# State-space block: all first-half rows of B by DMA, own convolution tap by tap, skip product at the second sum

## Chip, cores and metric

The kernel runs on the 8 cores of one Trainium2 chip, in float32 with some products in a split of float32 into two parts. The metric is device time in us of the slowest core. A core's engines are PE (matrix products), DVE (vector), ACT (scalar functions), POOL (GpSimd) and SP, which here only issues DMAs.

## Reference

Four batch elements of 1024 tokens and 128 channels go through four layers: `x += attention(layernorm(x))` with relu weights and 16 heads, `x += experts(layernorm(x))`, `x += state_space(layernorm(x))`, `x += experts(layernorm(x))`. The change lies in the third:

```python
x = resid * lax.rsqrt(jnp.mean(resid * resid, -1, keepdims=True) + EPS) * norm_w
skip = x @ skip_w.T
xe = x @ in_w.T                      # 256 channels
xc = causal_conv_4_taps(xe) + conv_b
xs = silu(xc)
delta = softplus(xs @ wd1.T @ wd2.T + wd2_b)
A = -exp(A_log)                      # 256 x 16
Bm, Cm = xs @ wb.T, xs @ wc.T        # 16 values a token
def step(h, inp):
    h = exp(d_l[:, :, None] * A) * h + (d_l * x_l)[:, :, None] * b_l[:, None, :]
    y_l = einsum('ben,bn->be', h, c_l)
y = (ys + xs * W_D) * silu(skip)
return resid + y @ out_w.T
```

## The kernel before

A pair of cores takes one batch element. Each core owns one half of its tokens (512, the "own" half); for attention and for the state it also needs the other half. The state's 256 channels are two tiles of 128 partitions (`MT` = 2, index `e`), its 16 states are the index `n`, and the 512 tokens of a half lie along the free axis.

The state-space block (`StateSpace`) works in 32 units `(h, n)`. Units 0 to 15 are the first (other) half. Of them only the state at the half's end is wanted, so no scan is needed: with `delta` summed up from the end (`suffix`), ACT makes the decay `exp(neg_a * suffix)` (`decay`, L1391) into one of three PSUM banks, and DVE multiplies it with the feed `dx * B` and adds up along the tokens into `carry` (`shrink`, L1448), once per channel tile. Units 16 to 31 are the own half: DVE scans (`scan`, L1462) with the decay, the feed and the carry of unit n; POOL multiplies the states with C (`multiply_out`, L1329), and PE adds the parts of all n up in PSUM with a product by the identity (L1595, the "sums"). For n = 15 DVE multiplies with C itself (L1466).

A feed is `dx` (both tiles, 1024 columns) times a row of B on all partitions. It is made in one of three ways, by the tables ahead of the class (`FEED_BY`):
- by POOL (`feed_on_pool`, L1181): the row of B comes by DMA from DRAM, broadcast, into one of `ROWS` = 4 places of `b_all`; SP loads the next when POOL has used the one four places back (`next_b`, L1333);
- by DVE (`feed_on_dve`, L1311): PE spreads the row over the partitions with a product of a broadcast column of the identity and `low` into a PSUM bank (`spread_row`, L1501);
- by ACT and PE (own half only): ACT multiplies the transposed `dx` with B's column (`scale_feed`, L1400), two buffers, and PE transposes it back into PSUM (`turn_feed`, L1544).

A feed for unit i needs the place of unit i - 4 in the ring `feed` to be walked (`SSM_RING` = 4). `walked` counts shrinks and scans.

Beside the first 16 units runs the preparation of the own half, in an order set by tables: `AT_DECAY` gives the decay j = 2i + e ahead of which ACT does a stage, `AT_UNIT` the unit ahead of which DVE, POOL or SP does, `FEEDS_AHEAD` the feeds that DVE makes ahead of a unit. The stages: POOL takes the roots (L1072) and a shift (L1358); ACT normalises (`normalise_own`, L1078), PE turns (L1094), ACT copies out (`xT_out`, L1099); PE does the convolution and in-projection in one, 4 products per channel tile, each product two instructions (`convolve`, L1108), after `walked` has reached `CONVOLVE_AT`; ACT loads the table of Silu, takes both tiles out (`channels_out`, L1113) and loads the other table again; PE lowers to B, C and the low rank of delta (L1119), ACT copies that (`low_out`, L1124), SP stores B and C rows to DRAM (`store_bc`, L1129) and reads them back row by row; PE raises (L1140), ACT takes the magnitude (L1147) and softens (L1153, L1155), DVE makes delta (L1161) and `dx` (L1188), PE turns `dx` (L1534) and ACT copies it (`dx_out`, L1427). The skip product (L1583) needs two PSUM banks of the decays, so it stands behind the last decay in PSUM, ahead of the sum of n = `SKIP_AT`.

## Time and profile before

| | us |
|---|---|
| median of 2 runs | 360.51 (354.18 and 366.85) |
| profiled execution | 356.21 |
| span of its slowest core (5) | 354.4 |
| span of its fastest core (6) | 346.7 |
| state-space block on core 5 | 220.9 to 314.4 |
| of it until the first scan | 220.9 to 260.7 |

The time of the profiled execution is that of the whole launch, the span runs from the first to the last instruction of a core. Attention and the first expert layer fill the time until 220.9, the second expert layer that from 314.4. All cores do the same work. They do not exchange data, and each has its own clock record.

### The profile page before, as it was taken

To read this page: it belongs to the slowest core of one execution; us is meant where nothing else is said; L and a number is where in the kernel's file an instruction comes from. 1 tells how busy PE (TensorE), PEld (TensorE's weight loads), DVE (VectorE), ACT (ScalarE), POOL (GpSimd) and SP (SyncE) were. 2 spreads that over 40 slices of the span, in tenths; PEclk is the share of its full clock that TensorE was granted. 3 is DMA by queue.
4 is the path that set the end of the run, shared out by engine and by line. 5 is a ranking of instruction groups with operands and counts; after the bars stand their busy time and mean duration, and the time that the engine had idled before them with its cause. 6 is when DMAs were issued, how large, how long until landed. Compare 5 with 4: busy or idle time off the path is not lost. (4 is left out here: it accounts for less than half of the span.)

```text
span 354.4 us, 4805 instructions; the slowest of 8 cores (346.7 to 354.4 us)
## 1 busy us (share of the span) xinstructions
PE 305.0 (86%) x1563; PEld 150.1 (42%) x1563; DVE 233.6 (66%) x433; ACT 211.6 (60%) x319; POOL 149.1 (42%) x122
## 2 busy tenths in 40 slices
PE   7999958999989988798988995978447999988994
PEld 3522312323323422565765552334124655546671
DVE  5377544678658555388964137884997997856552
ACT  1366735766587788344444164679859999502651
POOL 4069600120022000076438022895759887510652
PEclk9999996999999999999999996789755999999998
DMA  5277565600000000000000004052501433000000
GB/s 134 58 200 182 178 218 182 170 0 2 2 0 0 2 1 3 0 3 0 0 3 0 0 12 116 30 116 70 149 0 64 101 105 89 2 0 1 0 2 30
DMA packets 16730, 19.68 MB, mean 56 GB/s; under 512 B 3521, under 2 KB 9218, under 8 KB 16706
## 3 DMA queue, kind: packets, MB, share of 16 engines
q1 hardware_dynamic: 15842, 18.71, 19.2%
q10 hardware_dynamic: 864, 0.66, 0.9%
q8 instruction: 13, 0.21, 0.2%
q14 instruction: 11, 0.09, 0.1%
HBM read 14.78 MB, written 4.59 MB: 55 GB/s over the span
## 5 line engine op out<-in xcount | busy, mean ns | idle before, releaser
L283 ACT ACTIVATE att_w<-att_scores 128x1024 f32<-128x1024 f32 x76 | 75.8, 1027 | 35.2 <-PE att_scores L444 35.1
L359 DVE TENSOR_SCALAR att_w<-att_scores 128x1024 f32<-128x1024 f32 x52 | 63.7, 1225 | 35.8 <-PE att_scores L444 35.4
L806 POOL TENSOR_TENSOR ffn_hidden_low<-ffn_hidden,ffn_hidden_high 128x512 fp32r<-128x512 f32 x30 | 38.4, 1288 | 87.0 <-ACT ffn_hidden_high L827 86.9
L458 PE MATMUL att_psO<-att_w,att_v_in 128*32 128x512 f32 x512 | 69.2, 613 | 4.2 <-ACT att_oT L290 2.0
L444 PE MATMUL att_scores<-att_q,att_k 32*128 32x512 f32 x256 | 38.9, 504 | 6.7 <-DMA att_q<-att_strips_q 5.3
L444 PEld LDWEIGHTS att_scores<-att_q,att_k 32*128 32x128 f32 x256 | 17.7, 184 | 60.9 <-issue 52.9
L1329 POOL TENSOR_TENSOR ssm_part<-ssm_state,ssm_c_all 128x1024 f32<-128x1024 f32 x15 | 35.4, 2365 | 7.6 <-DVE ssm_state L1462 7.4
L862 DVE TENSOR_TENSOR ffn_silu<-ffn_silu,ffn_psC 128x512 f32<-128x512 f32 x24 | 16.4, 685 | 25.4 <-PE ffn_psC L915 23.4
L820 ACT ACTIVATE ffn_silu<-ffn_psP 128x512 f32<-128x512 f32 x30 | 18.0, 601 | 24.3 <-PE ffn_psP L687 24.1
L1595 PE MATMUL ssm_psX<-ssm_part,ident 128*128 128x512 f32 x60 | 31.6, 625 | 0.0
L1181 POOL TENSOR_TENSOR ssm_feed<-ssm_dx,ssm_b_all 128x1024 f32<-128x1024 f32 x12 | 28.1, 2360 | 8.1 <-DVE ssm_feed L1448 5.7
L827 ACT CAST ffn_hidden_high<-ffn_hidden 128x512 fp32r<-128x512 f32 x30 | 18.6, 620 | 10.8 <-DVE ffn_hidden L867 9.8
L1448 DVE SCALAR_TENSOR_TENSOR ssm_feed<-ssm_psD,ssm_feed 128x512 f32<-128x512 f32 x32 | 20.3, 686 | 6.4 <-ACT ssm_psD L1391 6.3
L867 DVE TENSOR_TENSOR ffn_hidden<-ffn_silu,ffn_psG 128x512 f32<-128x512 f32 x30 | 20.5, 687 | 4.2 <-PE ffn_psG L687 3.4
L1391 ACT ACTIVATE ssm_psD<-ssm_suffix,neg_a 128x512 f32<-128x512 f32 x32 | 20.3, 679 | 4.9 <-PEq L739 3.0
L1544 PEld LDWEIGHTS ssm_psX<-ident,ssm_scaled 128*128 128x128 f32 x104 | 13.8, 150 | 20.9 <-issue 12.1
L1400 ACT ACTIVATE ssm_scaled<-ssm_dx_turned,ssm_b_columns 128x256 f32<-128x256 f32 x52 | 22.1, 495 | 0.5 <-PE ssm_psX L1544 0.5
L1544 PE MATMUL ssm_psX<-ident,ssm_scaled 128*128 128x128 f32 x104 | 16.6, 287 | 6.0 <-ACT ssm_scaled L1400 6.0
L458 PEld LDWEIGHTS att_psO<-att_w,att_v_in 128*32 128x32 f32 x512 | 10.6, 109 | 23.1 <-issue 16.3
L1462 DVE TENSOR_TENSOR_SCAN ssm_state<-ssm_suffix,ssm_carry,ssm_psX 128x512 f32<-128x512 f32 x14 | 17.8, 1277 | 2.1 <-PE ssm_psX L1544 1.7
L687 PE MATMUL ffn_psP<-ffn_xnT_high,w_high 128*128 128x512 f32 x30 | 15.4, 514 | 4.1 <-DVE ffn_hidden L867 2.8
L1462 DVE TENSOR_TENSOR_SCAN ssm_state<-ssm_dx,ssm_carry,ssm_psX 128x512 f32<-128x512 f32 x12 | 15.4, 1280 | 2.6 <-PE ssm_psX L1544 2.4
(245 smaller groups left out, 521.9 us busy)
## 6 DMA issues: line engine op xcount, KB each, us to landing
ssm_c_all<-bc_rows SPq DMA_DIRECT2D x16, 256.0 KB, 3.3
ssm_b_all<-bc_rows SPq DMA_DIRECT2D x12, 256.0 KB, 3.8
att_strips_k<-att_two_terms SPq DMA_DIRECT2D x8, 256.0 KB, 4.1
att_strips_q<-att_two_terms SPq DMA_DIRECT2D x8, 256.0 KB, 5.0
w<-in_fc SPq DMA_DIRECT2D x1, 1024.0 KB, 9.2
att_q<-att_strips_q SPq DMA_DIRECT2D x1, 1024.0 KB, 7.2
att_k<-att_strips_k SPq DMA_DIRECT2D x1, 768.0 KB, 7.4
x<-in_x SPq DMA_DIRECT2D x2, 256.0 KB, 4.2
```

Of the source, the lines that this page charges most:

```text
L283: act.activation(w[:, u % W_RING], scores[u % RING][:, :].rearrange("p (h q) -> p h q", h=2), ACT.Relu, scale=SCALE).then_inc(act_relu, 1)
L359: dve.tensor_scalar(w[:, u % W_RING], scores[u % RING][:, :].rearrange("p (h q) -> p h q", h=2), SCALE, 0.0, ALU.mult, ALU.max).then_inc(d ...
L444: mm = pe.matmul(scores[u % RING][:, j * HALF:(j + 1) * HALF], qk["k"][r, g, kt * P:(kt + 1) * P], qk["q"][r, g, halves[half]], start=True ...
L458: mm = pe.matmul(psO[j * STRIP:(j + 1) * STRIP, :], v_in[:, kt, (g * HG + j) * VW:(g * HG + j) * VW + STRIP], w[:, (2 * m + j // 2) % W_RI ...
L806: pool.tensor_tensor(hidden_low[:, n % RING_H], hidden[:, n % RING_H], hidden_high[:, n % RING_H].bitcast(F32), ALU.subtract).then_inc(low ...
L867: dve.tensor_tensor(hidden[:, n % RING_H], silu[:, s % 2], psG[s % 2][:, :], ALU.mult).then_inc(hidden_ready, 1)
L1181: pool.tensor_tensor(self.feed[:, i % SSM_RING], self.dx[:, :, cols], b, ALU.mult).then_inc(self.pool_feed, 1)
L1329: pool.tensor_tensor(part_place(n), state[:, OWN_AT[n] % SSM_RING], c, ALU.mult).then_inc(pool_out, 1)
L1400: ins = act.mul(scaled[:, place % 2, t], dx_turned[:, t], b_columns[:, t, n:n + 1])
L1462: dve.tensor_tensor_scan(state[:, i % SSM_RING, e], decay_place(i, e)[0], made, carry[:, n, e:e + 1], ALU.mult, ALU.add).then_inc(walked, 1)
L1544: mm = pe.transpose(psF[e][:, t * P:(t + 1) * P], scaled[:, place % 2, t, e * P:(e + 1) * P], k.ident[:, :])
L1595: mm = pe.matmul(psY[e][:, :], k.ident[:, :], part_place(n)[:, e], start=False, stop=(n == MN - 1))
```

## The change

1. `FEED_ON_DVE` is units 0, 1, 3, 5, 7, 10 and 16 (before 0, 1, 3, 7, 11, 16 and 18), `FEED_ON_ACT` units 18 to 31 (before 19 to 31); POOL has the others, ten of the first half and unit 17.
2. The rows of B for all 16 units of the first half and unit 17 come by DMA, in one ring of four (`ROW_UNITS`), and DVE's feeds of the first half read them in SBUF. SP loads row i when feed i - 4 is done, and stores the own rows ahead of the load of unit 14's row (before: of unit 15's). The five spreads by PE and the four warming products are gone; the spread of unit 16 stays.
3. The own convolution goes tap by tap, both channel tiles in turn, the taps after units 0, 2, 4 and 6 are walked (before: tile 0 after unit 0, tile 1 after unit 5).
4. ACT's stages move: normalising ahead of decay 2 (3), turning xT out directly behind it (5), channels 16 (15), low_out 17 (16), magnitude 20 (19), softening 24 (21), columns 26 (22), dx_out 33 (34). DVE makes delta ahead of unit 12 (14), POOL the residual ahead of unit 20 (18).
5. The skip product stands ahead of the second sum (n = 1, before n = 10).

```diff
-FEED_ON_DVE = {0, 1, 3, 7, 11} | {OWN + n for n in (0, 2)}
-FEED_ON_ACT = {OWN + n for n in range(3, MN)}
+FEED_ON_DVE = {0, 1, 3, 5, 7, 10} | {OWN}
+FEED_ON_ACT = {OWN + n for n in range(2, MN)}
...
+ROW_UNITS = [i for i in range(len(UNITS)) if i < OWN or FEED_BY[i] == "pool"]
...
-FEEDS_AHEAD = {0: (0, 1), 1: (3,), 6: (7,), 9: (11,), 15: (16,)}
+FEEDS_AHEAD = {0: (0, 1, 3), 3: (5,), 7: (7,), 8: (10,), 15: (16,)}
...
-SKIP_AT = 10
+SKIP_AT = 1
...
-AT_DECAY = dict(normalise=3, xT_out=5, channels_out=15, low_out=16, magnitude=19, soften=21, columns=22, dx_out=34)
+AT_DECAY = dict(normalise=2, xT_out=2, channels_out=16, low_out=17, magnitude=20, soften=24, columns=26, dx_out=33)
-CONVOLVE_AT = 1, 6
-AT_UNIT = dict(make_delta=14, feed_own=15, store=10, residual=18)
+CONVOLVE_AT = 1, 3, 5, 7
+AT_UNIT = dict(make_delta=12, feed_own=15, store=14, residual=20)
...
+    def convolve_tap(self, pe, h, t, psC):
+        pe.wait_ge(self.k.made_ready, MC)
+        pe.wait_ge(self.xT_ready, h + 1)
+        pe.wait_ge(self.halo_ready, h + 1)
+        first = PAD + 1 - MC + t
+        for e in range(MT):
+            mm = pe.matmul(psC[e][:, :], self.k.conv_w[:, t, e * P:(e + 1) * P], self.xT[:, h, first:first + HALF], start=(t == 0), stop=(t == MC - 1))
+            if t == MC - 1:
+                mm.then_inc(self.conv_done, 1)
...
-                bank, count = spread_of(i)
-                dve.wait_ge(spread_done, count)
-                b = bank[:, :].unsqueeze(1).broadcast_to([P, MT, HALF])
+                if i < OWN:
+                    place = ROW_UNITS.index(i)
+                    dve.wait_ge(self.b_loaded[place % ROWS], (place // ROWS + 1) * 16)
+                    row = self.b_all[:, place % ROWS]
+                else:
+                    dve.wait_ge(spread_done, OWN_SPREADS.index(UNITS[i][1]) + 1)
+                    row = psB[:, :]
+                b = row.unsqueeze(1).broadcast_to([P, MT, HALF])
...
-                    sp.wait_ge(pool_feed, place - ROWS + 1)
-                    self.load_b(sp, POOL_FEEDS[place])
+                    wait_feed(sp, ROW_UNITS[place - ROWS])
+                    self.load_b(sp, ROW_UNITS[place])
```

The first instructions of DVE's units, before (`ssm_psX` holds a spread row, `ssm_psD` a decay):

```order
L1311 TENSOR_TENSOR ssm_feed<-ssm_dx,ssm_psX 128x1024 [waits ssm_spread_done,ssm_dx_ready] x2
L1448 SCALAR_TENSOR_TENSOR ssm_feed,ssm_carry<-ssm_psD,ssm_feed 128x512 [waits ssm_decay_ready,ssm_dve_feed]
L1448 SCALAR_TENSOR_TENSOR ssm_feed,ssm_carry<-ssm_psD,ssm_feed 128x512 [waits ssm_decay_ready]
L1311 TENSOR_TENSOR ssm_feed<-ssm_dx,ssm_psX 128x1024 [waits ssm_spread_done,ssm_dx_ready]
L1448 SCALAR_TENSOR_TENSOR ssm_feed,ssm_carry<-ssm_psD,ssm_feed 128x512 [waits ssm_decay_ready,ssm_dve_feed]
```

and now (`ssm_b_all` holds the rows that came by DMA):

```order
L1314 TENSOR_TENSOR ssm_feed<-ssm_dx,ssm_b_all 128x1024 [waits ssm_b_loaded0,ssm_dx_ready]
L1314 TENSOR_TENSOR ssm_feed<-ssm_dx,ssm_b_all 128x1024 [waits ssm_b_loaded1,ssm_dx_ready]
L1314 TENSOR_TENSOR ssm_feed<-ssm_dx,ssm_b_all 128x1024 [waits ssm_b_loaded3,ssm_dx_ready]
L1451 SCALAR_TENSOR_TENSOR ssm_feed,ssm_carry<-ssm_psD,ssm_feed 128x512 [waits ssm_decay_ready,ssm_dve_feed]
L1451 SCALAR_TENSOR_TENSOR ssm_feed,ssm_carry<-ssm_psD,ssm_feed 128x512 [waits ssm_decay_ready]
```

The feed of unit 3 moved ahead of the first shrink, and the second operand from PSUM to SBUF.

PE from the start of the own turn until it lowers, before:

```order
L1094 MATMUL ssm_psX<-ident,ssm_xr 128x128 x3
L1501 MATMUL ssm_psX<-low,ident 128x512 [waits ssm_dve_feed]
L1108 MATMUL ssm_psX<-ssm_xT,conv_w 128x512 [waits ssm_xT_ready,ssm_halo_ready,made_ready,ssm_walked]
L1108 MATMUL ssm_psX<-ssm_xT,conv_w 128x512 x3
L1108 MATMUL ssm_psX<-ssm_xT,conv_w 128x512 [waits ssm_xT_ready,ssm_halo_ready,made_ready,ssm_walked]
L1108 MATMUL ssm_psX<-ssm_xT,conv_w 128x512 x3
L1119 MATMUL ssm_psX<-ssm_xs,w_low 96x512 [waits ssm_xs_ready] x2
```

and now:

```order
L1091 MATMUL ssm_psX<-ident,ssm_xr 128x128 x3
L1115 MATMUL ssm_psX<-ssm_xT,conv_w 128x512 [waits ssm_xT_ready,ssm_halo_ready,made_ready,ssm_walked]
L1115 MATMUL ssm_psX<-ssm_xT,conv_w 128x512
L1115 MATMUL ssm_psX<-ssm_xT,conv_w 128x512 [waits ssm_xT_ready,ssm_halo_ready,made_ready,ssm_walked]
L1115 MATMUL ssm_psX<-ssm_xT,conv_w 128x512
L1115 MATMUL ssm_psX<-ssm_xT,conv_w 128x512 [waits ssm_xT_ready,ssm_halo_ready,made_ready,ssm_walked]
L1115 MATMUL ssm_psX<-ssm_xT,conv_w 128x512
L1115 MATMUL ssm_psX<-ssm_xT,conv_w 128x512 [waits ssm_xT_ready,ssm_halo_ready,made_ready,ssm_walked]
L1115 MATMUL ssm_psX<-ssm_xT,conv_w 128x512
L1127 MATMUL ssm_psX<-ssm_xs,w_low 96x512 [waits ssm_xs_ready] x2
```

Two runs of four products became four runs of two, each with its own wait for `walked`.

PE at the first sums (L1579, before L1595) of the own half, now (L1537 are the transposes of the scaled feeds, four a channel tile, in pairs of rows):

```order
L1537 MATMUL ssm_psX<-ident,ssm_scaled 128x128 [waits ssm_walked,ssm_own_ready]
L1537 MATMUL ssm_psX<-ident,ssm_scaled 128x128 x3
L1579 MATMUL ssm_psX<-ssm_part,ident 128x512 [waits ssm_pool_out]
L1537 MATMUL ssm_psX<-ident,ssm_scaled 128x128 [waits ssm_walked,ssm_own_ready]
L1537 MATMUL ssm_psX<-ident,ssm_scaled 128x128 x3
L1579 MATMUL ssm_psX<-ssm_part,ident 128x512
L1567 MATMUL ssm_psD<-ssm_xT,skip_w 128x512 [waits ssm_walked,ssm_dve_feed]
L1567 MATMUL ssm_psD<-ssm_xT,skip_w 128x512
```

where before it was:

```order
L1544 MATMUL ssm_psX<-ident,ssm_scaled 128x128 [waits ssm_own_ready]
L1544 MATMUL ssm_psX<-ident,ssm_scaled 128x128 x3
L1595 MATMUL ssm_psX<-ssm_part,ident 128x512 [waits ssm_pool_out]
L1595 MATMUL ssm_psX<-ssm_part,ident 128x512
L1544 MATMUL ssm_psX<-ident,ssm_scaled 128x128 [waits ssm_walked,ssm_own_ready]
L1544 MATMUL ssm_psX<-ident,ssm_scaled 128x128 x3
L1595 MATMUL ssm_psX<-ssm_part,ident 128x512 [waits ssm_pool_out]
```

The two skip products stand behind the first sum now, and the transposes of one more unit stand ahead of it.

## Rows read from the trace of the kernel before

**Rows 1.** Spans and granted clock of two cores, all of the execution.

```profile
core 1: 352.5 us, clock 0.947
...
core 5: 354.4 us, clock 0.939
```

**Rows 2.** Busy time by stage, core 5: length, engines, clock, DMA share, GB/s.

```profile
220.90:260.70 39.80, 29.36 (x73) 13.70 (x74) 31.15 (x86) 31.00 (x49) 29.86 (x14) 0.80 0.33 81
260.70:314.40 53.70, 46.84 (x190) 26.37 (x188) 46.47 (x39) 43.04 (x88) 38.37 (x20) 0.88 0.21 60
```

**Rows 3.** Groups of instructions by form, 220 to 260.7, core 5: busy, mean, idle.

```profile
L1181 POOL TENSOR_TENSOR ssm_feed<-ssm_dx,ssm_b_all 128x1024 f32<-128x1024 f32 x12 | 28.1, 2360 | 8.1 <-DVE ssm_feed L1448 5.7 <-issue 2.4
L1448 DVE SCALAR_TENSOR_TENSOR ssm_feed<-ssm_psD,ssm_feed 128x512 f32<-128x512 f32 x32 | 20.3, 686 | 6.4 <-ACT ssm_psD L1391 6.3
...
L1311 DVE TENSOR_TENSOR ssm_feed<-ssm_dx,ssm_psX 128x1024 f32<-128x1024 f32 x6 | 7.3, 1219 | 2.2 <-PE ssm_psX L1501 2.1
```

**Rows 4.** Timeline of DVE, 237 to 260.8, core 5: start, duration, instruction, idle before.

```profile
242.81 0.69 DVE L1448 SCALAR_TENSOR_TENSOR ssm_feed<-ssm_psD,ssm_feed 128x512 f32<-128x512 f32 x1 [5.25 <-ACT ssm_psD L1391]
...
246.38 1.22 DVE L1311 TENSOR_TENSOR ssm_feed<-ssm_dx,ssm_psX 128x1024 f32<-128x1024 f32 x1 [1.10 <-PE ssm_psX L1501]
247.52 0.68 DVE L1448 SCALAR_TENSOR_TENSOR ssm_feed<-ssm_psD,ssm_feed 128x512 f32<-128x512 f32 x1
...
248.13 0.69 DVE L1448 SCALAR_TENSOR_TENSOR ssm_feed<-ssm_psD,ssm_feed 128x512 f32<-128x512 f32 x1
```

**Rows 5.** Timeline of ACT, 234.5 to 247, core 5.

```profile
235.42 1.28 ACT L1410 ACT_TABLE_LOAD   x1
...
240.08 0.69 ACT L1113 ACTIVATE ssm_xs<-ssm_psX,conv_b 128x512 f32<-128x512 f32 x1 [2.68 <-PE ssm_psX L1108]
...
242.08 0.69 ACT L1391 ACTIVATE ssm_psD<-ssm_suffix,neg_a 128x512 f32<-128x512 f32 x1
```

**Rows 6.** Timeline of PE, 220 to 244, core 5: the two convolutions.

```profile
229.00 3.67 PE L1108 MATMUL ssm_psX<-ssm_xT,conv_w 128*128 128x512 f32 x8 [0.65 <-ACT ssm_xT L1099]
234.65 5.40 PE L1108 MATMUL ssm_psX<-ssm_xT,conv_w 128*128 128x512 f32 x8 [1.97 <-DVE ssm_feed L1448]
```

**Rows 7.** Busy time in steps of 1 us, core 5 (the 0.50 is the clock).

```profile
236.00:237.00 1.00, 1.00 (x3) 0.40 (x2) 1.00 (x5) 0.99 (x2) 1.00 (x2) 0.50 0.81 160
```

**Rows 8.** DVE's waits ahead of writes to the feeds, core 1.

```profile
  ACT ssm_psD L1391: 4.5, 3
```

**Rows 9.** Timeline of PE, own half, core 5.

```profile
269.74 3.62 PE L1595 MATMUL ssm_psX<-ssm_part,ident 128*128 128x512 f32 x4
273.15 0.79 PE L1544 MATMUL ssm_psX<-ident,ssm_scaled 128*128 128x128 f32 x4
...
296.70 1.88 PE L1583 MATMUL ssm_psD<-ssm_xT,skip_w 128*128 128x512 f32 x4
...
303.60 0.60 PE L1544 MATMUL ssm_psX<-ident,ssm_scaled 128*128 128x128 f32 x4
```

**Rows 10.** Timeline of DVE, own half, core 5.

```profile
274.08 2.58 DVE L1462 TENSOR_TENSOR_SCAN ssm_state<-ssm_dx,ssm_carry,ssm_psX 128x512 f32<-128x512 f32 x2 [2.43 <-PE ssm_psX L1544]
...
299.15 2.58 DVE L1462 TENSOR_TENSOR_SCAN ssm_state<-ssm_suffix,ssm_carry,ssm_psX 128x512 f32<-128x512 f32 x2 [1.73 <-PE ssm_psX L1544]
```

**Rows 11.** Timeline of ACT, own half, core 5.

```profile
266.22 1.70 ACT L1400 ACTIVATE ssm_scaled<-ssm_dx_turned,ssm_b_columns 128x256 f32<-128x256 f32 x4
...
269.05 1.70 ACT L1400 ACTIVATE ssm_scaled<-ssm_dx_turned,ssm_b_columns 128x256 f32<-128x256 f32 x4
```

**Rows 12.** Rows of B by DMA, core 5: time from issue to landing.

```profile
DMA to landing us min/median/max: 3.0/3.8/8.8
```

**Rows 13.** Timeline of POOL and DVE, end of the own half, core 5.

```profile
304.40 2.36 POOL L1329 TENSOR_TENSOR ssm_part<-ssm_state,ssm_c_all 128x1024 f32<-128x1024 f32 x1 [0.23 <-DVE ssm_state L1462]
...
305.65 1.65 DVE L1466 TENSOR_TENSOR ssm_soft<-ssm_state,ssm_c_all 128x512 f32<-128x512 f32 x1
...
308.53 0.69 DVE L1466 TENSOR_TENSOR ssm_soft<-ssm_state,ssm_c_all 128x512 f32<-128x512 f32 x1
```

51 lines of the change are left out of this document (12 added, 39 removed).

## Prediction

> **What bounds the kernel now.** I read the spans of the cores first, then the busy time by stage, then the groups of instructions of the stage that the change touches, then the timeline of each engine there, and last the granted clock in steps of 1 us. All numbers are of core 5, the slowest (354.4 us), unless another is named [rows 1]. The profiled execution took 356.21 us, so 1.8 us lie around its span; the two timed runs are 354.18 and 366.85, median 360.51. My sum is made against 356.21, which lies near the lower of the two.
>
> The change lies in the state-space block, 220.9 to 314.4. In its early half (units 0 to 15, until the first scan at 260.7) no engine is full: DVE is busy 31.15 of 39.8 us, ACT 31.00, POOL 29.86 and PE 29.36 [rows 2]. DVE sets the pace: the 32 shrinks need the decays in order, and DVE sits idle 6.4 us ahead of shrinks and 2.2 us ahead of its feeds, together 8.6 [rows 3]. The largest piece is one hole of 5.25 us [rows 4]. Behind it ACT, after a table load, waits 2.68 us for the second convolution and brings the next decay only at 242.08 [rows 5]. That convolution took 5.40 us where the first took 3.67 [rows 6], since the granted clock was at its lower level (0.50, 1.2 GHz) in the us after 236 [rows 7]; PE had been idle for 1.97 us ahead of it. On core 1 the same decay waits are 4.5 us, not 6.3 [rows 8]: the cores differ in this hole.
>
> In the own half (units 16 to 31, 260.7 to 314.4) PE is the bound once it runs: from 273.15 it goes without a pause, nine units to 296.70, 2.6 us each (per channel tile the transposes, 0.43, and one sum, 0.86). The skip product of 1.88 us (1.73 of them new in the row) stands in that run at 296.70 [rows 9], and DVE waits 1.73 us at 299.15 for what stands behind it [rows 10]. Ahead of that, DVE waits 2.43 us at 274.08, because PE began at the lower clock. ACT is close behind as a bound: its scaled products and decays take 2.83 us a unit (266.22 to 269.05) [rows 11], against PE's 2.6.
>
> **The early half, step by step.** A shrink follows the last at 0.61, a DVE feed takes 1.14 (246.38 to 247.52) [rows 4].
> (a) The five PE spreads and the four warming products go. DVE's waits for PE go with them: -2.2. Rows come by DMA instead: they land 3.8 us after issue in the median [rows 12], and are asked for when the feed four units earlier is done. Four units are at least 8 shrinks, 4.9 us, so the DMA is hidden; a row that lands late costs what it is late. SP is free for it, but the store of the own rows now stands ahead of the loads of units 14 and 15; I expect the store at 243.4 and the POOL feed of 14 at 250.1, so that is hidden too.
> (b) Feeds on DVE ahead of the first scan are 7, not 6: +1.14.
> (c) ACT normalises after two decays, not three, and turns out xT at once. PE's turn waits for it alone. Shrinks 0 and 1 end at about 227.5, decay 2 comes at 229.5: +2.0 idle.
> (d) The convolution runs in four taps of 4 instructions after units 0, 2, 4 and 6. At full clock a tap is 1.73 us, at half 3.4. The last tap starts at 238.1 and ends at 239.9. ACT does table load 1.28, two outputs of 0.69, table load 1.28, and decay 16 is there at 242.75. DVE meanwhile has feed 7, two shrinks, feed 10: with the wait under (f) it is done at 242.75 as well. The hole of 5.25 is gone: idle 0.1.
> (e) Magnitude now stands ahead of decay 20 (+1.05 idle), softening (1.05 and 1.06, 2.1 together) ahead of decay 24 with delta made at unit 12 (+1.45 idle).
> (f) A price that no row shows for this very form: a DVE feed now reads dx and B both from SBUF, beside POOL feeds that do so too. Nearest rows: the last C product on DVE, SBUF times SBUF of 128x512, took 1.65 us while POOL's product was under way (304.40 to 306.76) and 0.69 with POOL idle; POOL's own took its usual 2.36 [rows 13]. So a DVE feed that starts inside a POOL feed ends about one DVE feed after it. The bounds are 0 and a whole POOL feed (2.36, [rows 3]) for each of six feeds. Walking both queues, feed 3 waits 0.3, feeds 5 and 7 nothing (POOL is between two), feed 10 waits 1.1: +1.4. Below nothing the cost can't be, as the operands are as many.
> The Trainium skill, SBUF — State Buffer, "Who interferes with whom", says that a DVE instruction with two SBUF inputs contends with a GpSimd instruction that reads SBUF, and whoever issues first has the port for the whole instruction. By that rule, POOL too would be blocked where DVE comes first: then the small shift product that ACT waits for comes 0.6 later, which speaks against the change; the trace agrees for DVE (1.65 against 0.69) and no row of it shows POOL held up.
> Sum: before 8.6 idle; after 1.14 + 2.0 + 0.1 + 2.5 + 1.4 = 7.1, and 0.2 for small shifts: 7.3. The first scan comes at 259.4 instead of 260.7: -1.3.
> On core 1 the hole was 1.8 smaller [rows 8], so there the same sum gives +0.5.
>
> **The own half.** Unit 18 is now fed by ACT and PE (14 such units, not 13); one spread and one DVE feed (1.11 to 1.19) go. Both turned copies of dx come right after PE's turn, since they stand ahead of decay 33. ACT's first scaled product then starts at 262.1, not 266.22 [rows 11]. PE: two turns of unit 18 at the lower clock until 265.7, wait for unit 19 to 266.9, turn, sum, turn, sum until 272.1 (at the lower clock a turn is 0.86, a sum 1.72), then the skip product, 1.73 or 3.43, then unit 20. Before, unit 20's turn was at 273.15. With the clock back at about 272 it is 273.8: +0.6. After that ACT is the chain: its double buffer needs unit 20 turned (1.8 later), then nine units of 2.83, then 1.8, so unit 31 is turned 29.1 us after unit 20: 302.9. Before it was 303.60 [rows 9], with PE's run of 30.3 us, skip product included. Net -0.7 at the end of the chain; what follows (sums, gate, output) is unchanged. The bounds: 300.7 (-2.9), if only ACT's chain from 262.1 counts, and +1.0, if the whole skip product runs at the lower clock. I take the middle, since PE's run before was at the lower clock at 269.74, with 3.62 us for two sums, and at the higher one soon after 273.15 [rows 9].
>
> So the early gain of 1.3 is partly lost at the low clock, and core 5 gains 0.7. Core 1, at 352.5 now, gains nothing or loses 0.5. The slowest core is then near 353.7, and the time 353.7 + 1.8 = 355.5.
>
> **Rivals.**
> - *DVE and POOL collide (slower).* If feeds 3, 5, 7 and 10 each wait for a whole POOL feed (4 x 2.36 = 9.4) and only ACT's gap of 3.9 hides any of it, 9.4 - 3.9 - 1.4 (counted) = 4.1 more: 359.6. For it: the 1.65 against 0.69. Against it: POOL waits itself for shrinks between feeds (5.7 us idle), so DVE often comes first. It decides the sign from about three full waits on.
> - *PE stays at the lower clock (slower).* The fourth tap at half clock delays decay 16 by 1.7, the skip product at half clock costs 1.7 more: 355.5 + 3.1 = 358.6. The block's head has PE idle longer, the spreads and warming products being gone. For it: the mean granted clock is 0.80 in the early half and 0.88 in the next stage [rows 2], and 0.50 after 236 [rows 7]. Against it: taps keep PE at work more than half of the time.
> - *Every stall goes (faster).* Only ACT's chain counts, -2.9 on core 5 and some 2.2 on the slowest: 353.3. For it: the idle time is there. Against it: (c) and (e) put new waits in.
> - *The rows come late.* One row landing after the longest time seen, 8.8 [rows 12], against 4.9 from asking to use, costs 3.9 less what DVE has still to do, some 2.5: 358. Against it: the DMA share of the early half is 0.33 [rows 2].
>
> **How the numbers follow.** Forecast 0.42, collision 0.18, low clock 0.14, every stall goes 0.20, late rows 0.06. The likeliest is 355.5. All cases lie within 2% of 356.2 (349.1 to 363.3), which is about what a measurement of this kernel tells from no change. The price under (f) can go to six whole feeds, and collision with a low clock gives 363: 0.06 slower. Faster by 2% would need 7 of the 8.6 + 4.2 us of idle time to go with nothing new in its place: 0.03. The range 351.0 to 361.5 leaves the tails of both and the scatter between executions.
>
> **What would show it.** In the changed profile: no wait of DVE above 1.5 us before the first scan; DVE feeds between 1.1 and 2.5 us, the long ones overlapping POOL feeds; decay 2 as the first wait; the first scan some 38.5 us after the block's start on every core, with less difference between the cores than now. In the own half PE's wait for ACT's scaled products late in the run. Wrong would be: DVE feeds that never lengthen beside POOL, a remaining wait of ACT for the convolution above 1 us, or an own half shorter by 2 us or more.

## The result, and the profile after

The changed kernel takes 357.25 us in the median of 12 runs (355.78 to 383.97), the kernel before on the same chip 355.76 (11 runs). In some executions of either kernel one half of the chip shows a lower granted clock and the time is longer (up to 367 and 384 us here); the medians take these in and the ratio leaves them out. The ratio is 1.0065 with a 95% interval of 1.0042 to 1.0088: slower by 0.65%, some 2.3 us, where 0.7 us less had been forecast. It is inside 2%, which counts as no change, but the interval lies wholly above 1.

The spans of three cores of the profiled execution (356.66 us), to be held against [rows 1]:

```profile
core 1: 354.1 us, clock 0.936
...
core 5: 352.5 us, clock 0.935
...
core 7: 354.9 us, clock 0.932
```

Core 5, on which the prediction's sum was made, is shorter (354.4 to 352.5); core 1 is longer, and core 7, at 349.2 us before, is now the slowest. So the sum was made on a core that doesn't stand for the eight, as the table of all cores below shows.

Busy time of the two stages of core 5, columns as in [rows 2]: stretch, length, busy PE, PEld, DVE, ACT, POOL, clock, DMA share, GB/s.

```profile
220.00:259.40 39.40, 22.95 (x58) 10.31 (x58) 33.37 (x87) 31.93 (x51) 30.97 (x13) 0.72 0.45 115
259.40:312.00 52.60, 47.12 (x196) 27.12 (x196) 45.32 (x38) 43.58 (x90) 38.40 (x20) 0.94 0.22 61
```

The early half is 39.4 us against 39.8, the own half 52.6 against 53.7 [rows 2]. On core 5 that is a gain of 1.5, so what the others lose doesn't show in these sums. Where time is lost shows at the head of the block. Two small products of GpSimd stand there, `roots` (a power, 128x8) and `shift`; ScalarE needs both to normalise. Core 5 before, from the instruction of VectorE that masks the four halo columns (`ssm_xT<-ssm_xT,keep`, the "halo instruction", from which I count):

```profile
222.43 0.22 DVE L1470 TENSOR_SCALAR ssm_xT<-ssm_xT,keep 128x4 f32<-128x4 f32 x1
...
222.60 1.64 POOL L1072 TENSOR_TENSOR ssm_roots<-ssm_squares,minus_half 128x8 f32<-128x8 f32 x1 [6.13 <-DVE ssm_neg_mean L1066]
...
224.32 0.20 POOL L1358 TENSOR_TENSOR ssm_shift<-ssm_neg_mean,ssm_roots 128x4 f32<-128x4 f32 x1
...
224.55 1.66 ACT L1078 ACTIVATE ssm_xr<-x,ssm_shift,ssm_roots 128x128 f32<-128x128 f32 x4 [1.71 <-POOL ssm_shift L1358]
```

and now, all engines:

```profile
221.49 0.22 DVE L1473 TENSOR_SCALAR ssm_xT<-ssm_xT,keep 128x4 f32<-128x4 f32 x1
221.62 3.50 DVE L1314 TENSOR_TENSOR ssm_feed<-ssm_dx,ssm_b_all 128x1024 f32<-128x1024 f32 x3
221.66 2.67 POOL L1069 TENSOR_TENSOR ssm_roots<-ssm_squares,minus_half 128x8 f32<-128x8 f32 x1 [6.13 <-DVE ssm_neg_mean L1063]
...
224.41 0.76 POOL L1361 TENSOR_TENSOR ssm_shift<-ssm_neg_mean,ssm_roots 128x4 f32<-128x4 f32 x1
...
225.21 1.66 ACT L1075 ACTIVATE ssm_xr<-x,ssm_shift,ssm_roots 128x128 f32<-128x128 f32 x4 [3.92 <-POOL ssm_shift L1361]
...
227.01 1.09 PE L1091 MATMUL ssm_psX<-ident,ssm_xr 128*128 128x128 f32 x4 [8.84 <-ACT ssm_xr L1075]
...
229.51 0.69 DVE L1451 SCALAR_TENSOR_TENSOR ssm_feed<-ssm_psD,ssm_feed 128x512 f32<-128x512 f32 x1 [3.18 <-ACT ssm_psD L1394]
```

VectorE's first three feeds run without a gap, 3.50 us. GpSimd's `roots` starts 0.04 us after the first of them starts and takes 2.67 us; on all eight cores before it took 1.64. The shift product takes 0.76, before 0.20. ScalarE waits 3.92 us for it and normalises 3.7 us behind the halo instruction (now DVE L1473) where it was 2.1. Decay 2 follows the turned rows, and VectorE stands idle for 3.18 us. GpSimd, ScalarE and the shrink of decay 2 on core 1:

```profile
221.84 4.94 POOL L1069 TENSOR_TENSOR ssm_roots<-ssm_squares,minus_half 128x8 f32<-128x8 f32 x1 [6.13 <-DVE ssm_neg_mean L1063]
...
227.09 1.65 ACT L1075 ACTIVATE ssm_xr<-x,ssm_shift,ssm_roots 128x128 f32<-128x128 f32 x4 [5.63 <-POOL ssm_shift L1361]
...
231.38 0.69 DVE L1451 SCALAR_TENSOR_TENSOR ssm_feed<-ssm_psD,ssm_feed 128x512 f32<-128x512 f32 x1 [4.87 <-ACT ssm_psD L1394]
```

Here `roots` takes 4.94 us. The excesses, 1.03 and 3.30, are two feeds apart (2 x 1.14): it looks as if GpSimd got in behind the first feed on seven cores and behind the third on core 1. Before, VectorE's feeds read their row of B from PSUM and had no such effect.

Groups by form of core 5 up to the first scan (columns as in [rows 3]: busy, mean ns | idle before, and what ended it):

```profile
L1189 POOL TENSOR_TENSOR ssm_feed<-ssm_dx,ssm_b_all 128x1024 f32<-128x1024 f32 x11 | 27.6, 2524 | 6.7 <-DMA ssm_b_all<-bc_rows 3.4 <-DVE ssm_dx L1196 2.3 <-DVE ssm_feed L1451 1.0
L1451 DVE SCALAR_TENSOR_TENSOR ssm_feed<-ssm_psD,ssm_feed 128x512 f32<-128x512 f32 x32 | 20.3, 686 | 4.6 <-ACT ssm_psD L1394 4.4
...
L1314 DVE TENSOR_TENSOR ssm_feed<-ssm_dx,ssm_b_all 128x1024 f32<-128x1024 f32 x6 | 8.3, 1408 | 0.0
```

VectorE no longer waits for its rows (2.2 us before, 0.0 now), its idle ahead of shrinks is 4.6 and not 6.4, but a feed takes 1408 ns in the mean, not 1219, and one of GpSimd's 2524, not 2360. New is GpSimd's wait for rows by DMA, 3.4 us here and 1.2 to 7.3 on the other cores; before there was none. On the stretch of the old hole [rows 4, 5]:

```profile
237.99 1.53 DVE L1314 TENSOR_TENSOR ssm_feed<-ssm_dx,ssm_b_all 128x1024 f32<-128x1024 f32 x1
...
240.78 2.04 DVE L1314 TENSOR_TENSOR ssm_feed<-ssm_dx,ssm_b_all 128x1024 f32<-128x1024 f32 x1
...
243.98 0.69 DVE L1451 SCALAR_TENSOR_TENSOR ssm_feed<-ssm_psD,ssm_feed 128x512 f32<-128x512 f32 x1 [0.33 <-ACT ssm_psD L1394]
...
246.85 0.69 DVE L1451 SCALAR_TENSOR_TENSOR ssm_feed<-ssm_psD,ssm_feed 128x512 f32<-128x512 f32 x1 [0.88 <-ACT ssm_psD L1394]
...
250.70 1.29 DVE L1169 SCALAR_TENSOR_TENSOR ssm_delta<-ssm_psX,ssm_soft 128x512 f32<-128x512 f32 x2 [1.31 <-ACT ssm_soft L1163]
...
242.15 0.69 ACT L1394 ACTIVATE ssm_psD<-ssm_suffix,neg_a 128x512 f32<-128x512 f32 x1
```

Two feeds stand where VectorE stood idle for 5.25 us, and the waits left are 0.33, 0.88 and, at the softening, 1.31.

I read three lengths off every core's timeline: from the halo instruction to the first scan ("early"), from there to the first closing addition (`x<-x,ssm_psD`, "own"), and the rest. Means of eight cores, one profiled execution each, in us; "span" is the mean span of a core over all compared runs of a kernel, which scatters less than the slowest core does (standard error 0.1 to 0.4).

| kernel | early (least to most) | own | rest | span | ratio to before, 95% |
|---|---|---|---|---|---|
| before | 37.4 (36.6 to 38.3) | 51.7 | 41.6 | 350.2 to 350.5 | 1 |
| changed | 38.8 (37.9 to 40.4) | 51.2 | 41.9 | 352.5 | 1.0065 (1.0042 to 1.0088) |
| changed, again | 40.3 (38.2 to 42.0) | 51.4 | 42.0 | 352.8 | 1.0047 (1.0022 to 1.0071) |
| 1 first rows from PSUM | 37.3 (36.5 to 38.6) | 51.4 | 41.8 | 350.0 | 1.0015 (0.9998 to 1.0033) |
| 2 first feeds apart | 39.4 (39.2 to 40.1) | 50.9 | 42.1 | 352.4 | 1.0081 (1.0058 to 1.0103) |
| 3 normalisation back | 37.3 (36.6 to 38.7) | 51.6 | 41.7 | 350.5 | 1.0040 (1.0017 to 1.0062) |
| 4 rows alone | 38.4 (37.0 to 39.8) | 51.7 | 41.8 | 351.2 | 1.0041 (1.0020 to 1.0062) |
| 5 taps alone | 38.5 (38.1 to 39.0) | 51.7 | 42.0 | 351.8 | 1.0053 (1.0035 to 1.0071) |
| 6 taps, normalisation back | 38.3 (37.8 to 38.8) | 51.4 | 42.1 | 351.2 | 1.0028 (1.0010 to 1.0046) |
| 7 feeds out of the hole | 41.9 (40.7 to 43.0) | 51.1 | 41.9 | 353.9 | 1.0130 (1.0109 to 1.0151) |
| 8 halves, not taps | 39.1 (38.4 to 40.5) | 51.2 | 41.9 | 352.2 | 1.0084 (1.0061 to 1.0106) |
| 9 all rows from PSUM | 38.9 (38.1 to 40.0) | 51.3 | 41.8 | 352.1 | 1.0073 (1.0053 to 1.0093) |
| 10 ... skip at 10, spread early | 37.7 (37.2 to 39.0) | 51.1 | 41.7 | 350.9 | 1.0031 (1.0011 to 1.0051) |
| 11 skip at 10 | 39.3 (38.3 to 40.6) | 50.9 | 41.8 | 351.8 | 1.0084 (1.0067 to 1.0101) |
| 12 = 1 and 11 | 37.2 (36.5 to 37.7) | 51.1 | 41.6 | 350.2 | 1.0011 (0.9987 to 1.0035) |
| 13 = 12, spread early | 37.4 (36.6 to 38.8) | 51.2 | 41.7 | 349.9 | 0.9966 (0.9937 to 0.9996) |
| 14 own part alone | 37.2 (36.8 to 37.6) | 51.3 | 42.0 | 350.9 | 0.9971 (0.9939 to 1.0003) |
| 15 ring of three | 40.0 (38.3 to 41.2) | 51.1 | 41.9 | 353.4 | 1.0108 (1.0071 to 1.0146) |
| 16 hole filled, rows from PSUM | 35.1 (34.8 to 35.4) | 50.7 | 42.5 | 348.0 | 0.9896 (0.9867 to 0.9926) |
| 17 = 16 with halves | 35.7 (35.3 to 35.9) | 50.7 | 42.4 | 348.6 | 0.9949 (0.9931 to 0.9967) |

The two profiled executions of the changed kernel differ by 1.5 us in the mean of "early" (38.8 and 40.3). So a difference of less than 1.5 us against the changed kernel needs the columns of spans and ratios to bear it out.

Runs 13, 14, 16 and the second run of the changed kernel shared a chip session in which the kernel before itself was at 355.25 and not 354.1 in the median, while its mean core was at 350.5 as always; their ratios flatter them by up to 0.3%, and for them the column of spans is the better guide.

### The profile page after: what moved, and what is told of

It is laid out like the page before. It is cut to its first block and busy times, and to the rows that moved or that the text cites. A ratio compares the mean times of both kernels' runs of the same rounds, so it can differ in the third digit from the quotient of the medians.

```text
span 354.9 us, 4802 instructions; the slowest of 8 cores (347.8 to 354.9 us)
## 1 busy us (share of the span) xinstructions
PE 299.1 (84%) x1555; PEld 148.5 (42%) x1555; DVE 234.4 (66%) x433; ACT 212.7 (60%) x323; POOL 150.4 (42%) x121
## 5 line engine op out<-in xcount | busy, mean ns | idle before, releaser
L359 DVE TENSOR_SCALAR att_w<-att_scores 128x1024 f32<-128x1024 f32 x52 | 63.7, 1224 | 35.8 <-PE att_scores L444 35.3
L806 POOL TENSOR_TENSOR ffn_hidden_low<-ffn_hidden,ffn_hidden_high 128x512 fp32r<-128x512 f32 x30 | 38.4, 1287 | 88.4 <-ACT ffn_hidden_high L827 88.3
L444 PE MATMUL att_scores<-att_q,att_k 32*128 32x512 f32 x256 | 38.9, 504 | 6.9 <-DMA att_q<-att_strips_q 5.4
L444 PEld LDWEIGHTS att_scores<-att_q,att_k 32*128 32x128 f32 x256 | 17.7, 184 | 60.9 <-issue 52.6
L1579 PE MATMUL ssm_psX<-ssm_part,ident 128*128 128x512 f32 x60 | 31.3, 614 | 0.0
L1403 ACT ACTIVATE ssm_scaled<-ssm_dx_turned,ssm_b_columns 128x256 f32<-128x256 f32 x56 | 23.7, 496 | 1.5 <-PE ssm_psX L1537 1.5
L1537 PE MATMUL ssm_psX<-ident,ssm_scaled 128*128 128x128 f32 x112 | 18.7, 296 | 6.4 <-ACT ssm_scaled L1403 6.4
L1537 PEld LDWEIGHTS ssm_psX<-ident,ssm_scaled 128*128 128x128 f32 x112 | 14.9, 153 | 21.7 <-issue 11.1
L1465 DVE TENSOR_TENSOR_SCAN ssm_state<-ssm_dx,ssm_carry,ssm_psX 128x512 f32<-128x512 f32 x14 | 17.9, 1279 | 2.2 <-PE ssm_psX L1537 1.7
```

The source lines that it names most:

```text
L359: dve.tensor_scalar(w[:, u % W_RING], scores[u % RING][:, :].rearrange("p (h q) -> p h q", h=2), SCALE, 0.0, ALU.mult, ALU.max).then_inc(d ...
L444: mm = pe.matmul(scores[u % RING][:, j * HALF:(j + 1) * HALF], qk["k"][r, g, kt * P:(kt + 1) * P], qk["q"][r, g, halves[half]], start=True ...
L806: pool.tensor_tensor(hidden_low[:, n % RING_H], hidden[:, n % RING_H], hidden_high[:, n % RING_H].bitcast(F32), ALU.subtract).then_inc(low ...
L1403: ins = act.mul(scaled[:, place % 2, t], dx_turned[:, t], b_columns[:, t, n:n + 1])
L1465: dve.tensor_tensor_scan(state[:, i % SSM_RING, e], decay_place(i, e)[0], made, carry[:, n, e:e + 1], ALU.mult, ALU.add).then_inc(walked, 1)
L1537: mm = pe.transpose(psF[e][:, t * P:(t + 1) * P], scaled[:, place % 2, t, e * P:(e + 1) * P], k.ident[:, :])
```

## Experiments

**Is it the feeds out of SBUF at the head (1 to 4)?** Run 1 gives VectorE's feeds 0 and 1 their rows from PSUM again (and two spreads by TensorE with them) and leaves the DMA rows, the order and the places as changed.

```diff
                     row = self.b_all[:, place % ROWS]
+                    if i < 2:
+                        dve.wait_ge(spread_done, i + 1)
+                        row = psX[4 - i][:, :]
...
+                for i in range(2):
+                    spread_row(MR + UNITS[i][1], 0, psX[4 - i])
                 self.turn(pe, own, psT)
```

> The changed kernel, with one thing put back: VectorE reads the rows of B for units 0 and 1 from PSUM banks that TensorE's spreads fill (the rows still come by DMA as well, and unit 3's is still read from SBUF). Theory (port): the three feeds that VectorE runs back to back out of SBUF at the head of the block hold up GpSimd's roots (2.67 us on seven cores and 4.94 on core 1, against 1.64 before) and its shift product (0.76 against 0.20), and with them the normalisation and decay 2. Then roots takes 1.64 and the shift 0.20 here, the normalisation starts about 1.6 us earlier after the halo instruction (2.1 us behind it, not 3.7), decay 2's wait falls from 3.2 us to about 0.6 (VectorE also waits about 1.0 for the two spreads), and the first scan starts about 36.3 us behind the halo instruction, not 37.9 to 39.6: the whole 1.6 to 3 us shorter than the changed kernel, 354.3 to 355.7. Rival (clock): it is the low TensorE clock without the warming products (turn 1.09 us against 0.60, taps 0.85 each): roots would stay at 2.67 and the first scan move by 0.5 at most. Rival (order): the normalisation ahead of decay 2 costs it whatever GpSimd does: first scan at 37.9 still.

Timeline of GpSimd and ScalarE at the head, core 5 of run 1:

```profile
216.92 1.64 POOL L1069 TENSOR_TENSOR ssm_roots<-ssm_squares,minus_half 128x8 f32<-128x8 f32 x1 [6.13 <-DVE ssm_neg_mean L1063]
...
218.63 0.20 POOL L1364 TENSOR_TENSOR ssm_shift<-ssm_neg_mean,ssm_roots 128x4 f32<-128x4 f32 x1
...
218.87 1.65 ACT L1075 ACTIVATE ssm_xr<-x,ssm_shift,ssm_roots 128x128 f32<-128x128 f32 x4 [2.32 <-POOL ssm_shift L1364]
```

`roots` takes 1.64 us on all eight cores, the normalisation starts 2.2 us behind the halo instruction, and no core waits for decay 2 by more than 0.25 us. The mean first scan moves from 38.8 to 37.3 us, and the ratio from 1.0065 to 1.0015. The forecast of 36.3 was missed by 1.0: feed 3, still out of SBUF, takes 1.84 us beside GpSimd's first feed, and feeds 5 and 7 up to 2.7. VectorE does wait again, 1.1 us for the two spreads, and is still earlier. For this part of the loss the clock rival falls: the turn ran at the lower clock as in the changed kernel (421 ns a transpose, granted clock 0.50 over the 10 us behind the halo instruction on all cores of both), and what moved is GpSimd's 1.6 us. The rival of the order alone falls too: the normalisation still stands ahead of decay 2.

Run 4 is the other side: the kernel before with only its rows moved to DMA.

```diff
-EARLY_SPREADS = [i for i in range(OWN) if FEED_BY[i] == "dve"]
+EARLY_SPREADS = []
+ROW_UNITS = [i for i in range(len(UNITS)) if i < OWN or FEED_BY[i] == "pool"]
...
-                bank, count = spread_of(i)
-                dve.wait_ge(spread_done, count)
+                    dve.wait_ge(self.b_loaded[place % ROWS], (place // ROWS + 1) * 16)
+                    row = self.b_all[:, place % ROWS]
...
-AT_UNIT = dict(make_delta=14, feed_own=15, store=10, residual=18)
+AT_UNIT = dict(make_delta=14, feed_own=15, store=14, residual=18)
```

> The kernel before with the first part of the change alone: VectorE's five feeds of the first half read their row of B from SBUF, by DMA; the feeds stay on their engines, and decays, convolution and skip product at their old places. Theory (port): the two feeds back to back hold up GpSimd: roots 2.67 us and shift 0.76 (1.64 and 0.20 before), the normalisation 3.7 us behind the halo instruction and not 2.1. It stands ahead of decay 3 here, so VectorE gets a new wait of about 1.1 us there; its waits for spreads (1.0 at the head, 1.1 at unit 11) are gone, and feeds 7 and 11 take up to 1 us more each where GpSimd's feed holds the port. First scan 0.6 us earlier to 0.6 later than before in the mean of the cores (36.8 to 38.0 us behind the halo instruction); whole within 0.2% of before. Rival (rows are a clean gain, as the prediction had it): roots as before, first scan 2.1 us earlier, whole 0.4 to 0.6% faster.

GpSimd and VectorE at the head of core 1 of run 4, with two feeds back to back:

```profile
217.22 2.35 DVE L1307 TENSOR_TENSOR ssm_feed<-ssm_dx,ssm_b_all 128x1024 f32<-128x1024 f32 x2
217.26 3.81 POOL L1072 TENSOR_TENSOR ssm_roots<-ssm_squares,minus_half 128x8 f32<-128x8 f32 x1 [6.13 <-DVE ssm_neg_mean L1066]
...
224.29 0.69 DVE L1444 SCALAR_TENSOR_TENSOR ssm_feed<-ssm_psD,ssm_feed 128x512 f32<-128x512 f32 x1 [1.75 <-ACT ssm_psD L1387]
```

`roots` takes 2.67 us on four cores and 3.81 on the other four, again one feed (1.14) apart. The rows alone make the early half 1.0 us longer in the mean (38.4, expected at most 38.0) and the kernel 0.41% slower, twice the 0.2% that I allowed. The rival that took the prediction's view, a clean gain of 2.1 us, is out. Two more things in this run keep its 1.0 us from being the port's price alone. The wait for unit 11's spread was not saved but moved: before it was 1.1 us, with 0.5 at the softening behind it; now it is 0, with 1.7 to 1.9 at the softening. And TensorE, without its spreads, ran at the lower clock: 0.50 over the 10 us behind the halo instruction on every core, where before had 0.76 to 0.84. Five of the cores then show ScalarE waiting 0.2 to 1.05 us for the product ahead of the softening, longest on core 0:

```profile
239.43 3.24 PE L1140 MATMUL ssm_psX<-low,wd 97*128 97x512 f32 x4 [1.30 <-ACT low L1124]
...
242.71 0.60 ACT L1147 ACTIVATE ssm_soft<-ssm_psX 128x512 f32<-128x512 f32 x1 [1.05 <-PE ssm_psX L1140]
```

The same product took 1.96 us on core 0 before. What belongs to `roots` is better read inside the run: the four cores with 3.81 us reach the first scan at 39.2 in the mean, the four with 2.67 at 37.6, though feed 3 takes 2.9 us on the latter and 1.2 on the former.

Run 2 sets the feeds apart: `FEEDS_AHEAD = {0: (0,), 1: (1,), 2: (3,), 3: (5,), ...}`.

> The changed kernel with VectorE's first three feeds set apart: feed 0, shrink 0, feed 1, shrink 1, feed 3, all still out of SBUF. Theory (port): roots gets in behind feed 0 at the latest, so it takes 2.67 us or less on every core and never 4.94; the shift product may still fall into feed 1 and end up to 1.2 us late. First scan 37.3 to 38.3 us behind the halo instruction on every core, none at 39.6 by a late normalisation; whole 0 to 1.7 us shorter than the changed kernel. Rivals (clock, order): no difference in roots, and none in the first scan beyond 0.3 us.

`roots` takes 2.67 on all eight cores and never 4.94, as expected, and the cores agree better. But the first scan comes at 39.2 us, not 37.3 to 38.3, since decay 2 is no earlier and feed 3, which had been built inside its wait, now stands behind it: the wait is 4.38 us, not 3.2. Run 3 puts the old places back: `AT_DECAY = dict(normalise=3, xT_out=5, ...)`.

> The changed kernel with ScalarE's normalisation back ahead of decay 3 and its copy of the turned rows ahead of decay 5. Theory (port): roots and shift are as late as in the changed kernel (2.67 and 0.76 us), but decays 2 to 4 no longer wait for all of the chain; VectorE's wait of 3.2 us shrinks to 1.0 to 1.9, the taps start 0 to 1 us later and still end ahead of decay 16. First scan 1.2 to 1.9 us earlier than in the changed kernel (36.0 to 36.7 us behind the halo instruction on most cores): whole 355.3 to 356.2. Rival (clock): VectorE's wait only moves to the convolution, whose taps at the low clock end after decay 15: first scan within 0.5 us of the changed kernel's.

The wait of 3.2 us becomes 0.52 and 0.58 on seven cores, the mean first scan 37.3 (on two cores within the expected 36.0 to 36.7; on core 0, where `roots` took 4.94, the two waits are 2.2 and 0.6), and the whole gains 0.9 us by the ratios. VectorE now waits 0.3 to 1.8 us for the row of feed 10 on five cores. Thus the loss at the head is a chain: feeds, `roots`, shift, normalisation, decay 2; it can be cut at its first link (run 1) or its last (run 3).

The changed kernel itself ran once more.

> The changed kernel itself, on the chip of the other experiments. Theory (port): roots takes 2.67 or 4.94 us and nothing between, as the three feeds let GpSimd in behind the first or the third, and 1.64 on no core; first scan 37.9 to 40.6 us behind the halo instruction; whole 0.5 to 0.9% slower than before.

`roots` is as expected (2.67 us on seven cores, 4.94 on core 3); the first scan is at up to 42.0 us, later than expected. It shows what else makes the cores differ. VectorE and GpSimd on core 2 of that run:

```profile
237.78 2.80 DVE L1314 TENSOR_TENSOR ssm_feed<-ssm_dx,ssm_b_all 128x1024 f32<-128x1024 f32 x1
...
256.60 0.69 DVE L1451 SCALAR_TENSOR_TENSOR ssm_feed<-ssm_psD,ssm_feed 128x512 f32<-128x512 f32 x1 [2.06 <-POOL ssm_feed L1189]
...
  DMA ssm_b_all<-bc_rows: 7.3, 4
```

Feed 7 takes 2.80 us there, GpSimd waits 7.3 us for rows, and VectorE then waits 2.06 us for GpSimd. Only cores 4 and 5 have feed 7 at 1.22 us, and their first scan is at 38.2; the six others are at 39.7 to 42.0. A core in which the two engines meet badly once seems to stay behind. GpSimd's wait for rows alone does not tell which core that is: core 4 waits 5.6 us for rows here and is early, and in the first execution of the changed kernel core 3 waits 7.3 us and has its first scan at 39.3, core 2 1.9 us and 40.4.

**What filled the hole (5 to 9).** Run 5 has the taps and the new places, with VectorE's rows from PSUM.

```diff
-AT_DECAY = dict(normalise=3, xT_out=5, channels_out=15, low_out=16, magnitude=19, soften=21, columns=22, dx_out=34)
+AT_DECAY = dict(normalise=2, xT_out=2, channels_out=16, low_out=17, magnitude=20, soften=24, columns=26, dx_out=33)
-CONVOLVE_AT = 1, 6
-AT_UNIT = dict(make_delta=14, ...)
+CONVOLVE_AT = 1, 3, 5, 7
+AT_UNIT = dict(make_delta=12, ...)
```

> The kernel before with the convolution by tap and the new places of decays, delta and normalisation alone: VectorE's rows still come from PSUM, warming products and skip product as before. Theory (port): with no feed out of SBUF on VectorE, roots takes 1.64 us and the shift 0.20 on every core, VectorE's wait for decay 2 is 0.2 to 0.6 us, and the convolution's hole of 3.55 or 5.25 us is gone for 0.4 to 0.9 us of waits and 1.3 us at soften: first scan 35.0 to 36.2 us behind the halo instruction on every core, against 36.5 to 38.3. Whole 0.3 to 0.6% faster than before: 352.0 to 353.1. Rival (order or clock): normalisation ahead of decay 2, or taps at the low clock, cost as much as the hole did: decay 2's wait stays at 3 us or a hole of over 2 us is seen at channels_out; first scan at 37.5 or later, whole no faster than before.

My theory missed here. `roots` is 1.64 us and decay 2's wait 0.5, but the hole is still there, 3.65 us on every core, with the granted clock at 1.00 from 10 to 20 us behind the halo instruction, and unit 11's spread is late. VectorE of core 0, run 5:

```profile
240.50 0.69 DVE L1459 SCALAR_TENSOR_TENSOR ssm_feed<-ssm_psD,ssm_feed 128x512 f32<-128x512 f32 x1 [3.65 <-ACT ssm_psD L1402]
...
244.00 1.22 DVE L1322 TENSOR_TENSOR ssm_feed<-ssm_dx,ssm_psX 128x1024 f32<-128x1024 f32 x1 [1.78 <-PE ssm_psX L1512]
```

Run 6 has the old places of the normalisation as well.

> The run before this (taps alone) with the normalisation ahead of decay 3 and the copy of turned rows ahead of decay 5, as in the kernel before. Theory: with roots on time the place of the normalisation is worth little: first scan within 0.6 us of the taps alone, whole within 0.2% of it. Rival (order): 1.5 us earlier than the taps alone, as putting it back was in the changed kernel.

It is 0.1 us earlier at the first scan and 0.6 in mean span: the place matters little when `roots` is on time. Run 7 takes feeds 7 and 10 of the changed kernel out of the stretch: `FEEDS_AHEAD = {..., 6: (7,), 9: (10,), ...}`.

> The changed kernel with VectorE's feeds 7 and 10 built at units 6 and 9 instead of 7 and 8, so on both sides of the stretch in which ScalarE loads two tables and makes the channels (4.0 us). Theory (the hole was filled, not removed): VectorE waits 2.0 to 3.3 us for the decay behind the channels, where the changed kernel waits 0.4, and the first scan comes 1.0 to 2.5 us later (39.5 to 41 us in the mean against 38.9). Rival (the taps removed it): the wait stays under 1 us and the first scan within 0.5.

```profile
243.97 0.69 DVE L1451 SCALAR_TENSOR_TENSOR ssm_feed<-ssm_psD,ssm_feed 128x512 f32<-128x512 f32 x1 [3.65 <-ACT ssm_psD L1394]
```

The hole is back, 3.65 us on three cores and 5.15 to 5.45 on the others, and the whole is 0.65% slower than changed. (Feed 7 takes 2.4 us here and feed 10 1.2, together 0.3 us more than in the changed kernel, on all cores but one: the rest is the hole.) So the hole was filled by two feeds (1.22 and 2.04 us) and not removed. Run 8 undoes the taps alone (`CONVOLVE_AT = 1, 6`, one channel tile each).

> The changed kernel with the own convolution in two halves of the channels at units 1 and 6, as before, and everything else as changed. Theory: the second half (3.7 us, or 5.4 at the low clock) starts behind unit 5 and would end 18 to 20 us behind the halo instruction, the last tap at 17.4 to 18.2: VectorE's wait at the channels grows by 0 to 0.5 us where TensorE's clock is full and by 1.5 to 2 where it is low; first scan in the mean 0.5 to 1.5 us later. Rival (once feeds lie in the hole the taps bring nothing): within 0.3 us on every core.

First scan 39.1 against 38.8 in the mean, below what I expected and as the rival had it; against the second execution of the changed kernel (40.3) it is earlier, and the mean span is 352.2 against 352.5. So no gain by the taps shows in the changed kernel. Run 9 asks whether all six rows can come by spreads, each placed ahead of the turn or of a tap.

> The changed kernel with all six of VectorE's early rows of B spread by TensorE into two PSUM banks (each spread just ahead of a tap or the turn) and only GpSimd's by DMA; feeds, taps, decays and skip product stay as changed. Theory (port): no VectorE feed reads its row from SBUF, so none takes more than 1.22 us, roots takes 1.64 and the shift 0.20, GpSimd's feeds 2.4 at most; VectorE waits about 1.0 us for the first two spreads and 1.3 for soften. First scan 35.0 to 36.6 us behind the halo instruction (changed kernel 37.9 to 40.4): whole 0.3 to 0.7% faster than before, 351.7 to 353.1 where before takes 354.2. Rival (the six spreads hold up taps and turn on TensorE, which is why the change took them off): waits for PE of over 1.5 us in the mean, first scan at 37 or later, whole no faster than before.

The rival has it. No feed is over 1.22 us and `roots` is 1.64, but the spread of unit 5 stands behind tap 0 on TensorE and VectorE waits for it 0.6 us on three cores and 2.0 to 2.5 on five; it waits 1.4 us for GpSimd on top. So in the changed order of TensorE the rows by DMA did take a cost off the path, and put another in its place.

**The own half (10 to 14).** Run 11 has `SKIP_AT = 10` in the changed kernel, run 12 that together with run 1, run 13 also `own_spread(0)` ahead of `columns()`, run 10 both in run 9.

Run 11:

> The changed kernel with the skip product back at sum 10. Theory: the own half gains in the changed kernel (first scan to the last additions 50.7 to 51.9 us against 51.4 to 52.1) partly by the skip product at sum 1, ahead of the stretch in which the sums wait for nothing else; back at 10 the own half takes 0.3 to 0.8 us more, and the first half nothing. Rival: the gain is the ScalarE feed of unit 18 and the earlier columns, and the skip product costs nothing at either place: within 0.2 us.

Run 12:

> The changed kernel with both put back: rows of units 0 and 1 from PSUM, and the skip product at sum 10. If the two are independent: own half 50.7 to 51.0 us on most cores (51.2 with the skip product at sum 1), first half as with the rows alone (36.5 to 38.6 us, mean 37.3): whole 0.1% faster than with the rows alone, 354.0 on a chip where before takes 354.1. If the skip product at sum 10 costs what I expected at first, own half 51.6 or more and the whole 0.1 to 0.2% slower.

Run 10:

> The run before this with the skip product back at sum 10 and the spread of the own unit 0 ahead of the columns and the W_D products, not behind them. Expected: no wait for that spread ahead of the first scan (0.3 to 0.9 us on some cores of the changed kernel), own half 0.3 us shorter. Whole 0.1 to 0.2% faster than the run before this: 351.2 to 352.7. Rival: what goes there is found again as another wait ahead of the first scan or in the own half: same as the run before this.

Run 13:

> The changed kernel with rows of units 0 and 1 from PSUM, the skip product at sum 10, and the spread of the own unit 0 ahead of the columns. Expected: the wait of 0.3 to 0.9 us for that spread ahead of the first scan (five of eight cores with the first two edits) is gone, the mean first scan 0.4 us earlier (36.8 us behind the halo instruction): whole 0.1% faster than with the first two edits, 353.7 to 354.0; against before within 0.2%.

With the skip product at sum 10 the own half is 50.7 us on five cores of run 11, 50.9 in the mean and not the 51.6 that I expected: at sum 1 it brings nothing and costs about 0.3 of the own half, here and between runs 1 and 12 (51.4 and 51.1). The whole doesn't show it: the ratio of run 11 is no better than that of the changed kernel, and its mean span is 351.8 against 352.5. The early spread takes away VectorE's wait for it (0.3 to 0.9 us) on every core of runs 10 and 13; run 10, which also has the skip product back, gains 1.2 us of mean span over run 9, run 13 only 0.3 over run 12. Run 14 is the kernel before with unit 18 fed by ScalarE (`FEED_ON_ACT` from `OWN + 2`).

> The kernel before with the own half's feeds of the change alone: unit 18's feed by ScalarE and TensorE instead of VectorE. First half as before (36.5 to 38.3 us), own half 51.0 to 51.4 us in the mean against 51.7: whole 0.05 to 0.2% faster than before. Rival: the gain of the own half in the changed kernel belongs to the earlier columns and delta: own half at 51.7 still.

Own half 51.3 us, as expected, but mean span 350.9 against 350.5: no gain in the whole that these runs can show.

**Is it the ring of rows (15)?** VectorE and GpSimd now share four slots. A longer ring was not tried; run 15 shortens it to three.

> The changed kernel with a ring of three rows of B in place of four. Theory (the shared ring makes GpSimd late): a row is asked for only when the unit three ahead of it has its feed, VectorE's units among them, and lands 3.8 us after it is asked for, so GpSimd waits for rows longer than in the changed kernel (1.2 to 8.2 us a core there): 10 us or more a core, VectorE waits for GpSimd ahead of the first scan on every core, and the first scan comes 2 us or more later (changed kernel 38.8 and 40.3 us in the mean of two executions). Rival (rows are ahead anyway): within 0.5 us of the changed kernel.

The waits came elsewhere than expected: VectorE waits for rows itself, 2.0 to 2.3 us ahead of feed 3 and 2.0 to 3.2 ahead of feed 10, and GpSimd 3.1 to 5.2 and not over 10. The first scan is at 40.0, between the two executions of the changed kernel, and the mean span is 353.4 against 352.5 and 352.8. So the ring is short enough to matter at three; that at four it makes GpSimd late is what the trace says (waits for DMA of 1.2 to 8.2 us where before had none), not what this run shows. What a ring of more than four would give stays open.

**A version that beats both (16, 17).** Built on the kernel before: taps; the old normalisation places; feeds 7 and 11 at units 7 and 8; VectorE's rows all from PSUM, unit 11's spread ahead of the last tap; unit 18 by ScalarE; own spread early.

```diff
-FEEDS_AHEAD = {0: (0, 1), 1: (3,), 6: (7,), 9: (11,), 15: (16,)}
+FEEDS_AHEAD = {0: (0, 1), 1: (3,), 7: (7,), 8: (11,), 15: (16,)}
...
                 for t in range(MC):
+                    if t == MC - 1:
+                        early_spreads("tap")
                     pe.wait_ge(walked, CONVOLVE_AT[t] * MT)
```

> The kernel before with: convolution by tap and its places, normalisation and turned copy where before had them, feeds 7 and 11 of VectorE at units 7 and 8 (in ScalarE's stretch of tables and channels), all rows of VectorE from PSUM with unit 11's spread ahead of the last tap, unit 18's feed by ScalarE, own spread early; skip product at sum 10 and warming products as before. Theory (port, and a hole that is filled by feeds): roots 1.64 us on every core, no wait over 1.5 us at the channels (3.65 with the taps alone), no wait for unit 11's spread (1.8 there): first scan 34.5 to 35.8 us behind the halo instruction against 36.5 to 38.3 before; whole 0.4 to 0.9% faster than before, 351.0 to 352.8. Rival (GpSimd becomes late when VectorE no longer waits, as with all rows from PSUM, 1.4 us): first scan at 36.3 to 37.3, whole within 0.3% of before.

VectorE of core 0, all its waits of over 0.6 us behind the head, and its first scan:

```profile
239.98 0.69 DVE L1459 SCALAR_TENSOR_TENSOR ssm_feed<-ssm_psD,ssm_feed 128x512 f32<-128x512 f32 x1 [1.21 <-ACT ssm_psD L1402]
...
243.87 0.69 DVE L1459 SCALAR_TENSOR_TENSOR ssm_feed<-ssm_psD,ssm_feed 128x512 f32<-128x512 f32 x1 [0.88 <-ACT ssm_psD L1402]
...
247.71 1.29 DVE L1172 SCALAR_TENSOR_TENSOR ssm_delta<-ssm_psX,ssm_soft 128x512 f32<-128x512 f32 x2 [1.30 <-ACT ssm_soft L1166]
...
256.43 2.46 DVE L1473 TENSOR_TENSOR_SCAN ssm_state<-ssm_psD,ssm_carry,ssm_feed 128x512 f32<-128x512 f32 x2
```

First scan 34.8 to 35.4 us on every core, own half 50.7 to 50.8, mean span 348.0 against 350.5, ratio 0.9896. The rival (GpSimd late) did not come. Run 17 has the convolution in halves.

> The version that beats both (feeds 7 and 11 at units 7 and 8, rows of VectorE from PSUM, own spread early, unit 18 by ScalarE) with the own convolution in two halves at units 1 and 6, as in the kernel before. Theory (taps matter once feeds fill the hole): the second half starts behind unit 5, is 3.7 us long, or 5.4 at the low clock, and ends later than the last tap, so the wait at the channels is 2.5 to 4 us and not 1.2: first scan 36.3 to 38 us behind the halo instruction, whole 0.4 to 0.8% slower than the version by tap. Rival (the feeds' places are all of it, as the small effect of undoing the taps in the changed kernel would have it, 0.3 us): first scan within 0.5 us of 35.1, whole within 0.15% of it.

The wait at the channels is 1.57 us and not 1.21, the first scan 35.7 against 35.1, mean span 348.6 against 348.0: taps are worth some 0.6 us here. By difference, the feeds' places and unit 11's spread are most of the rest: run 6, without them, has its first scan at 38.3. Neither side had it quite: the expected cost in the first scan was two to five times too large, the rival's 0.5 a little small.

## Why the prediction was wrong, step by step

The time of 357.25 us lies in the range, but the forecast had the sign wrong: 0.7 us gained, 2.3 lost.

- **(a) Rows.** VectorE's 2.2 us of waits for PE did go, though 1.1 of it, at unit 11, comes back at the softening when nothing else is changed (run 4). "The DMA is hidden" held for VectorE but not for GpSimd, which waited 3.4 us on core 5 and up to 7.3: its rows are now asked for in the order of all units.
- **(b), (e)** The seventh feed costs its 1.14 and the new places 2.19 (0.88 and 1.31) where 2.5 was forecast.
- **(c) Decay 2: the step that failed.** Forecast 2.0 us of idle, measured 3.18 on core 5 and 4.87 on core 1. The forecast took the chain ahead of the normalisation as it was; it began 1.6 us later on seven cores and 3.3 on one. On core 5 decay 2 is used 8.0 us behind the halo instruction (221.49 to 229.51), where the forecast's 229.5 stood 7.1 us behind it (222.43). With the first two rows from PSUM the idle is under 0.25 (run 1), and the mean first scan is 1.5 us earlier, as much as the mean of the eight cores had lost.
- **(d) The hole.** Forecast 0.1 us of idle, measured 0.33: right in size. The forecast put both the taps and the two feeds into the hole and did not say which does what. Taps bring nothing that shows in run 8 and 0.6 us in run 17, the two feeds 1.6 to 3.0 (run 7 against the two executions of the changed kernel). And the 5.25 us that it was to save stood on three cores (2, 4, 5); the five others had 3.55.
- **(f) The shared port.** VectorE's side was forecast at 1.4 and measured at 1.13 on core 5 (0.31 and 0.82) and 2.35 on core 2. GpSimd's side was weighed at 0.6 for the shift product and given no place in the sum; it was 1.6 us on seven cores (1.03 in `roots`, 0.56 in the shift) and 3.3 on one. I walked the queues of feeds, named the shift in passing and left out `roots` ahead of it, though all that ScalarE makes next hangs on them. The Trainium skill, SBUF — State Buffer, "Who interferes with whom", says that the pair of ports that VectorE and GpSimd share is an exclusive lock: whoever issues first gets it for the whole instruction, and the other fully blocks. The trace agrees on both sides: VectorE's feeds take 1.22 to 3.4 us (the longest in run 7), GpSimd's `roots` grows in steps of one feed (2.67, 3.81, 4.94). [Rows 13] showed one side of it only, and I let that weigh against the rule.
- **The sum.** For core 5 it gave -1.3 and 0.4 came (38.3 to 37.9). For core 1 it gave +0.5 and +3.0 came; six of the eight lost 1.3 to 3.0 us, and only cores 4 and 5 gained. To forecast from the slowest core was the second mistake: the long hole is no property of the kernel (run 14 has the early half of before, and 3.5 to 3.6 us on all eight cores). Most cores before looked like core 0:

```profile
239.49 0.69 DVE L1448 SCALAR_TENSOR_TENSOR ssm_feed<-ssm_psD,ssm_feed 128x512 f32<-128x512 f32 x1 [3.55 <-ACT ssm_psD L1391]
```

- **The own half.** Forecast -0.7 at its end with -1.3 brought in, so +0.6 of its own; measured -1.0 on core 5 and -0.5 in the mean. Unit 20 was turned 12.6 us behind the first scan (at 259.42), not 14.4: the granted clock was back at 1.00 (2.4 GHz) by 270 us and the skip product took 1.88 at 270.29.

```profile
270.29 1.88 PE L1567 MATMUL ssm_psD<-ssm_xT,skip_w 128*128 128x512 f32 x4
272.01 0.60 PE L1537 MATMUL ssm_psX<-ident,ssm_scaled 128*128 128x128 f32 x4
```

- **The rivals.** "DVE and POOL collide" had the mechanism and the sign, with 0.18, but priced four whole waits among the feeds (359.6). "PE stays at the lower clock": the early half did fall from 0.80 to 0.72, yet run 1 has most of the loss back with the granted clock where it was (0.939 in the mean of its runs, the changed kernel 0.938, before 0.945), so that was not the price of this part; run 4 shows a share of it, not separated. (The terms of this rival add to 3.4, not the 3.1 that its sum uses.) "The rows come late" did not come for VectorE, which waited for no row in the changed kernel, and "every stall goes" did not come. The parts do not add: rows alone cost 0.4% (run 4), taps and places alone 0.5% (run 5), all together 0.65%, since the changed table of feeds fills a hole that run 5 leaves open.
- **The signs named ahead.** Decay 2 was the first wait, as said, but above 1.5 us; a VectorE feed took 2.75 us on core 2, above the 2.5; and the first scans lie further apart than before (37.9 to 40.4, before 36.6 to 38.3) where less difference was forecast.
- **Why the slowest core loses more than the mean.** Run 1 has a mean core 0.2 us faster than before (350.0 against 350.2 in the same session), but its slowest core is at 352.7 against 352.2 in the mean of the runs. The reading is that feeds out of SBUF add a chance of 1 to 3 us per core, and the time is that of the worst of eight. This is worked out from the spans; no run tries it by itself.

## What to carry to other kernels

Before an operand moves from PSUM to SBUF, list what the other engine of the port pair issues in that very stretch, the small instructions first: here two small products that the next engine waited for cost 1.6 us on seven cores and 3.3 on one. A hole in which an engine waits for table loads elsewhere can be filled with its own later work (run 16); count what fills it before giving the credit to what shortens it. On eight cores, make the sum for each core, or for the mean and the spread apart, and not for the one that happened to be slowest.

## What the runs showed of the hardware that was not expected

- A GpSimd instruction that meets back-to-back VectorE feeds (both inputs in SBUF, 128x1024) ends a whole number of feeds late: +1.03, +2.17 or +3.30 us on 1.64. Which one varies from core to core. With three feeds it was the first on seven cores and the third on one in four executions (both of the changed kernel, runs 3 and 11), the first on all eight in two (runs 7 and 8), and never the second; with two feeds the first on four and the second on four (run 4), and five and three (run 15).
- With one input in PSUM there is no such delay: `roots` took 1.64 us on all cores of before and of runs 1, 5, 6, 9, 10, 12 to 14, 16 and 17.
- A shorter own half was followed by a longer rest: 41.6 us in the kernel before, 42.5 in run 16, with the same instructions. On core 1 of the changed kernel the granted clock is 0.73 from 348 to 351 us, where the same instructions had 0.90 before, and five products there keep TensorE busy for 1.61 us and not 1.15. Why the clock falls earlier was not tried.
